# Stage 2 of a graph network: the rows turned in 32x32 blocks on VectorE, two casts moved to ScalarE, the residual's addition moved to VectorE

## What was changed

For groups 2 to 96, VectorE turns the 32x32 blocks of `ar` by one `transpose` into `blocks`, three groups ahead. Four DMAs write the blocks to a table in device memory, each to its place, and one DMA reads them back with channels in the partitions into `staged`; `tH` and `tL` are made from there. Groups 0, 1 and 97 are still turned by TensorE. The casts `rH` of hidden blocks 0 and 2 are done by ScalarE, those of blocks 1 and 3 stay on VectorE. The residual's addition goes from GpSimd to VectorE. The output has two pairs of accumulators in place of one, with `pair[0]`, which held the transposes, as the second. The buffers reused for staging are those of `W1s`, `W2s`, `Ws` and `Ms`; the last two are loaded at the start of stage 3 instead of in stage 1. GpSimd's small copy of the indices is gone, and the loops of stage 2 are written out.

```diff
+    ht_table = nc.dram_tensor("ht_table", (2, QUADS, SQ, KC, QUADS, P), FP32, kind="Internal").ap()
...
-        Ws = sb("Ws", [P, KC, CH])
-        Ms = sb("Ms", [P, KC, CH])
+        WM = sb("WM", [P, 2, KC, CH])
+        Ws, Ms = WM[:, 0, :, :], WM[:, 1, :, :]
...
+        def by_tensor(k):
+
+            return k in (0, 1, NG - 1)
+
...
+        blocks = W2s[:].rearrange("p a b -> p (a b)")
+        staged = [WM[:].rearrange("p a b c -> p (a b c)"), W1s[:].rearrange("p a b -> p (a b)")]
...
-        hT_ps, z_ps, y_ps = pair[0], [pair[1][:, 0, :], pair[1][:, 1, :], pair[2][:, 0, :], pair[2][:, 1, :]], bank
+        hT_ps, z_ps = pair[0], [pair[1][:, 0, :], pair[1][:, 1, :], pair[2][:, 0, :], pair[2][:, 1, :]]
+        y_ps = [[pair[0][:, c, :] for c in range(KC)], [bank[c][:, :] for c in range(KC)]]
...
+            def turned_part(k, c, n):
+
+                if by_tensor(k):
+                    return hT_ps[:, c, 0:n]
+                return staged[k % 2][:, c * GC:(c + 1) * GC].rearrange("p (q t n) -> p t q n", q=QUADS, t=T)
+
+            def nodes_of(part, k):
+
+                return part if by_tensor(k) else part.rearrange("p (t q n) -> p t q n", q=QUADS, t=T)
 
...
+                def load_turned(k):
+                    if not exists(k) or by_tensor(k):
+                        return
+                    if k == 3:
+                        sp.wait_ge(q_made, 1)
+                    sp.wait_ge(ht_out[k % 2], 16 * QUADS * exchanges(k))
+                    after(sp, tl_kept, k - 1)
+                    sp.dma_start(staged[k % 2], ht_table[k % 2].rearrange("b p c q n -> (b p) (c q n)")
+                                 ).then_inc(ht_in[k % 2], 16)
...
+                def store_blocks(k):
+                    if not exists(k) or by_tensor(k):
+                        return
+                    sp.wait_ge(blocks_made, blocks_until(k))
+                    after(sp, ht_in[k % 2], 16 * (exchanges(k) - 1))
+                    for q in range(QUADS):
+                        sp.dma_start(ht_table[k % 2, :, :, :, q, :].rearrange("b p c n -> p c b n"),
+                                     blocks[q * SQ:(q + 1) * SQ, :].rearrange("p (c b n) -> p c b n", c=KC, b=QUADS)
+                                     ).then_inc(ht_out[k % 2], 16)
...
-                        p, n = group_shape(k)
-                        pool.wait_ge(h2n_done, k + 1)
-                        pool.nop(nofuse=True)
-                        pool.tensor_tensor(xbuf(k, s)[0:p, 0:n, :], xbuf(k, s)[0:p, 0:n, :], hr[0:p, h, 0:n, :],
-                                           ALU.add).then_inc(xh2_done, 1)
...
+                def gather(k):
+                    if not exists(k):
+                        return
+                    s = k % AU
+                    p, n = group_shape(k)
+                    if k >= AU:
+                        if by_tensor(k - AU):
+                            pool.wait_ge(t2_made, turns_until(k - AU))
+                        else:
+                            pool.wait_ge(blocks_made, blocks_until(k - AU))
+                    pool.nop(nofuse=True)
+                    pool.memset(ar[0:p, s, 0:n, :], 0.0).then_inc(a2_clear, 1)
+                    pool.wait_ge(a2_clear, k + 1)
+                    pool.nop(nofuse=True)
+                    for j in range(n):
+                        pool.indirect_dma_start(ar[0:p, s, j, :], None, sum_table[:, :],
...
+                def high(k, m):
+                    if not exists(k) or m not in HIGH_BY_ACT:
+                        return
+                    n = columns(k)
+                    after(act, y_made, k - 1)
+                    act.wait_ge(r_kept, k * HC + m + 1)
+                    act.activation(rH[:, k % 2, m, 0:n], r32[:, m, 0:n], ACT.Copy).then_inc(rh_act, 1)
...
+                def keep_high(k):
+                    if not exists(k):
+                        return
                     n = columns(k)
-                    act.wait_ge(t2_made, k + 1)
+                    if by_tensor(k):
+                        act.wait_ge(t2_made, turns_until(k))
+                    else:
+                        act.wait_ge(ht_in[k % 2], 16 * exchanges(k))
                     after(act, z_made, (k - 1) * HC)
                     for c in range(KC):
-                        last = act.activation(tH[:, s, c, 0:n], hT_ps[:, c, 0:n], ACT.Copy)
+                        last = act.activation(nodes_of(tH[:, k % 2, c, 0:n], k), turned_part(k, c, n), ACT.Copy)
                     last.then_inc(th_kept, 1)
 
...
+                def step(k):
+                    keep_y(k - 2)
+                    pieces = norm(k + 3)
+                    hidden(k, 0)
+                    high(k, 0)
+                    keep_high(k + 1)
+                    for piece in pieces[0:2]:
+                        piece()
+                    hidden(k, 1)
+                    for piece in pieces[2:4]:
+                        piece()
+                    hidden(k, 2)
+                    high(k, 2)
...
+                def residual(k):
+                    if not exists(k):
+                        return
+                    p, n = group_shape(k)
+                    dve.wait_ge(h2n_done, k + 1)
+                    dve.tensor_tensor(xbuf(k)[0:p, 0:n, :], xbuf(k)[0:p, 0:n, :], hr[0:p, k % AU, 0:n, :],
+                                      ALU.add).then_inc(xh2_done, 1)
+
+                def turn_blocks(k):
+
+                    if not exists(k) or by_tensor(k):
+                        return
+                    dve.wait_ge(h2_done, k + 1)
+                    if k > 2:
+                        dve.wait_ge(ht_out[(k - 1) % 2], 16 * QUADS * exchanges(k - 1))
+                    dve.transpose(blocks.rearrange("p (b t n) -> p t b n", b=KC * QUADS, t=T),
+                                  ar[:, k % AU, :, :].rearrange("p t (b n) -> p t b n", n=SQ)).then_inc(blocks_made, 1)
...
+                def keep_low(k):
+                    if not exists(k):
+                        return
                     n = columns(k)
                     dve.wait_ge(th_kept, k + 1)
                     for c in range(KC):
-                        last = dve.tensor_tensor(tL[:, s, c, 0:n], hT_ps[:, c, 0:n],
-                                                 tH[:, s, c, 0:n].bitcast(FP32), ALU.subtract)
+                        last = dve.tensor_tensor(nodes_of(tL[:, k % 2, c, 0:n], k), turned_part(k, c, n),
+                                                 nodes_of(tH[:, k % 2, c, 0:n].bitcast(FP32), k), ALU.subtract)
                     last.then_inc(tl_kept, 1)
 
...
+                    else:
+                        dve.wait_ge(rh_kept, k * (HC - len(HIGH_BY_ACT)) +
+                                    sum(1 for i in range(m + 1) if i not in HIGH_BY_ACT))
+                    dve.tensor_tensor(rL[:, k % 2, m, 0:n], r32[:, m, 0:n], rH[:, k % 2, m, 0:n].bitcast(FP32),
                                       ALU.subtract).then_inc(rl_kept, 1)
 
-                def step(at):
-                    stats(back(at, 2), 0)
-                    keep_low(back(at, -1))
-                    stats(back(at, 2), 1)
-                    high(at, 0)
-                    low(at, 0)
-                    high(at, 1)
-                    low(at, 1)
-                    add(back(at, -2))
-                    high(at, 2)
-                    low(at, 2)
-                    high(at, 3)
-                    low(at, 3)
-                    most(at)
...
+                def step(k):
+                    stats(k - 2, 0)
+                    low(k, 0)
+                    stats(k - 2, 1)
+                    high(k, 1)
+                    low(k, 1)
+                    keep_low(k + 1)
+                    add(k + 3)
+                    turn_blocks(k + 3)
+                    low(k, 2)
+                    residual(k + 3)
+                    high(k, 3)
+                    low(k, 3)
+                    most(k)
...
+                add(1)
+                keep_low(0)
+                residual(0)
+                residual(1)
+                residual(2)
+                add(2)
+                turn_blocks(2)
+                for k in range(NG + 2):
+                    step(k)
...
+                def step(k):
+                    if k + 1 < NG - 1:
+                        turn(k + 1)
                     for m in range(HC):
-                        hidden(at, m)
-                        output(back(at, 1), m)
+                        hidden(k, m)
+                        if m == 0 and k + 1 == NG - 1:
+                            turn(k + 1)
```

More of the change, by code:

```diff
@@ L30 @@
 CA = CH + 16
+SQ = 32
+QUADS = P // SQ
 def back(at, lag):
@@ L893, in turn_over @@
             for _ in range(times):
-                pe.matmul(target, ident[:], Ws[:].rearrange("p a b -> p (a b)"), start=True, stop=True)
+                pe.matmul(target, ident[:], W1s[:, 0, :], start=True, stop=True)
         next_phase()
@@ L916, in stays, with exists, turns_until, blocks_until @@
```

(206 more changed lines are left out.)

83 lines of the change are left out of this document (21 added, 62 removed).

## What the kernel has to compute

```python
h = relu(layernorm(x))                                  # rows of 256 channels
msg = relu(h[src] + edge_attr)
agg = zeros_like(h).at[dst].add(msg)
z = (h + agg) @ W1 + b1                                 # 256 -> 512
z = (z - mean(z)) / sqrt(var(z) + EPS) * gamma + beta   # over all nodes
y = relu(z) @ W2 + b2                                   # 512 -> 256
# y is normalized over all nodes, then x1 = x + h + relu(...)
# second layer: x1 + relu(h1 @ W + segment_sum((h1 @ M)[src], dst)), h1 = relu(layernorm(x1))
```

## Where the time went without the edit

| | |
|---|---|
| profiled execution: span | 2446.4 us |
| median of 3 runs | 2449.05 us |
| whole span, busy: TensorE, VectorE, ScalarE, GpSimd | 96%, 84%, 70%, 70% |
| 1000 to 1400 us, busy: TensorE, VectorE, ScalarE, GpSimd | 400.00, 346.72, 246.08, 278.09 us of 400 |
| 1000 to 1400 us: granted TensorE clock, DMA engines' share, rate | 1.00, 0.42, 151 GB/s |
| 620 to 1585 us: VectorE `rL` (L1184) | x326, 225.9 us, mean 693 ns |
| 620 to 1585 us: VectorE `yst` (L1155) | x163, 112.0 us, mean about 688 ns |
| 620 to 1585 us: VectorE `tL` (L1143) | x162, 104.0 us, mean 683 ns |
| 1620 to 2000 us (stage 3): DMA engines' share | 1.00 |

### Its profile

How to read it: one execution, slowest core, us unless ns; L and a number is a source line. 1 busy time by engine, 2 the same in 40 slices (tenths; PEclk the granted TensorE clock), 3 DMA queues, 4 the chain that set the end, 5 groups by cost and what they waited for, 6 DMA issues and landing times. The chain is left out here.

```text
span 2446.4 us, 48745 instructions
## 1 busy us (share of the span) xinstructions
PE 2354.5 (96%) x12271; PEld 2013.5 (82%) x12271; DVE 2052.5 (84%) x5707; ACT 1713.3 (70%) x3449; POOL 1708.5 (70%) x1599
## 2 busy tenths in 40 slices
PE   7999998799999999999999999979999999989997
PEld 6888886588888888888888888858989888969996
DVE  8999997598888888888888888967777777749996
ACT  6999997466666666666666666638888888846664
POOL 5777777577767667767766666717777777767774
PEclk8999999899999999999999999999999999999999
DMA  8888995323444444444444344349999999765662
GB/s 257 283 278 275 278 277 170 124 58 127 152 150 158 163 151 147 146 146 166 153 147 145 145 164 154 141 173 405 405 411 413 413 413 413 294 197 162 173 177 88
DMA packets 242978, 531.73 MB, mean 217 GB/s; under 512 B 53856, under 2 KB 141177, under 8 KB 231442
## 3 DMA queue, kind: packets, MB, share of 16 engines
q1 hardware_dynamic: 182434, 459.36, 51.2%
q0 software_dynamic: 59808, 70.24, 10.2%
q10 hardware_dynamic: 592, 0.54, 0.1%
HBM read 340.23 MB, written 286.84 MB: 256 GB/s over the span
## 5 line engine op out<-in xcount | busy, mean ns | idle before, releaser
L1020 POOL DMA_INDIRECT ar<-sum_table,idx x392 | 462.3, 1179 | 177.6 <-issue 96.5
L1067 ACT ACTIVATE r<-pair,bnC,bnA 128x512 f32<-128x512 f32 x392 | 305.9, 781 | 380.2 <-PE pair L1268 377.7
L1471 POOL DMA_INDIRECT x1d_table<-x1r,slot x392 | 383.8, 979 | 139.8 <-issue 123.9
L1175 DVE CAST rH<-r 128x512 fp32r<-128x512 f32 x392 | 391.0, 997 | 97.7 <-ACT r L1067 97.7
L1694 PE MATMUL pair<-Ws,h1T 128*128 128x256 f32 x1568 | 358.7, 382 | 8.9 <-DVE orr L1602 7.4
L1694 PEld LDWEIGHTS pair<-Ws,h1T 128*128 128x128 f32 x1568 | 290.2, 190 | 52.1 <-issue 14.3
L1284 PE MATMUL bank<-rH,W2h 128*128 128x512 f32 (+1 forms) x784 | 305.6, 390 | 1.8 <-ACT yr L1081 1.8
L1284 PE MATMUL bank<-rL,W2h 128*128 128x512 f32 (+1 forms) x784 | 305.7, 390 | 0.0
L1284 PE MATMUL bank<-rH,W2l 128*128 128x512 f32 (+1 forms) x784 | 305.0, 389 | 0.0
L836 PE MATMUL bank<-hr 128*128 128x257 f32 (+1 forms) x1568 | 274.2, 329 | 9.6 <-ACT hr L535 9.6
L1184 DVE TENSOR_TENSOR rL<-r,rH 128x512 fp32r<-128x512 f32 x392 | 271.1, 691 | 13.5
(11 more groups left out here) (239 smaller groups left out, 5234.1 us busy)
## 6 DMA issues: line engine op xcount, KB each, us to landing
xr<-in_x SPq DMA_DIRECT2D x186, 512.0 KB, 3.9
xy_kept<-xy_table SPq DMA_DIRECT2D x57, 1024.0 KB, 20.7
x_table<-x1r SPq DMA_DIRECT2D x97, 512.0 KB, 19.8
out<-orr SPq DMA_DIRECT2D x97, 512.0 KB
xy_table<-xr SPq DMA_DIRECT2D x89, 512.0 KB, 2.6
xy_table<-yr SPq DMA_DIRECT2D x89, 512.0 KB, 3.3
xyr<-xy_table SPq DMA_DIRECT2D x32, 1024.0 KB, 21.0
sum_table<-e_tot SPq DMA_DIRECT2D x99, 128.0 KB, 4.5
```

The costliest lines, as they stand in the source:

```text
L1020: pool.indirect_dma_start(ar[0:p, s, j, :], None, sum_table[:, :], bass.IndirectOffsetOnAxis(ap=idx[0:p, s, j:j + 1], axis=0), bounds_chec ...
L1067: act.activation(r32[:, m, 0:n], z_ps[m][:, 0:n], ACT.Relu, bias=bnC[:, m:m + 1], scale=bnA[:, m:m + 1]).then_inc(r_kept, 1)
L1175: dve.tensor_copy(rH[:, s, m, 0:n], r32[:, m, 0:n]).then_inc(rh_kept, 1)
L1471: pool.indirect_dma_start(x1d_table[:, :], bass.IndirectOffsetOnAxis(ap=slot[0:p, part, s * T + j:s * T + j + 1], axis=0), x1r[0:p, s, j, ...
```

## Expected

The prediction took TensorE's own work in stage 2 to bound the kernel: 2449 us, less 81 us for transposes removed, plus 6 us for VectorE's longer start and little elsewhere, gives 2374 us, 8 times in 10 within 2355 to 2420.

## On the chip

The edit saved 3.4% of the run time.

The kernel after takes 2367.36 us (median of 4 runs, 2364.99 to 2372.93) against 2449.81 us of the kernel before, also 4 runs: ratio 0.9662, 95% interval 0.9644 to 0.968, 82 us less. The profiled execution's span fell from 2446.4 to 2364.2 us.

What follows compares the result with a forecast made beforehand.

Steps and rivals of the forecast that it cites:

- TensorE's own work set the pace: Stage 2: TensorE never pauses; without eight transposes its period falls from 11.81 to about 10.95 us, 81 us in 95 groups.
- Adds nothing to it; 48 products remain: Stage 2, TensorE: the change gives it no new work; a group's 48 remaining products fill the other 11.02 us.
- VectorE keeps up at 9.9 us a group: Stage 2: VectorE's work falls from 10.6 to 9.9 us a group, residual and block transpose included, under TensorE's 10.95 us.
- The long casts stand behind GpSimd's addition: Stage 2, VectorE: casts of 1003 ns end with GpSimd's 2447 ns addition; once that leaves, each takes 0.42 us.
- The moves were charged as a condition: Stage 2: two casts to ScalarE and the residual to VectorE count in bringing VectorE to 9.9 us, under 10.95 us.
- VectorE's longer start, +6 us: Stage 2's start: two more residuals, an addition and a transpose cost some 5 us; with little elsewhere, 6 us were added.
- The trip through memory: Stage 2: turned rows go through device memory, 1 MB more a group; three groups ahead leaves about a period.

## Looking back

### Why the prediction was right, and the step that it left out

**TensorE's own work set the pace: right.** The prediction said that a group's eight transposes leave TensorE and shorten its period from 11.81 to about 10.95 us, 81 us in 95 groups. The main cause of the 82 us is that these transposes left an engine that never paused: the mean period fell from 11.79 to 10.98 us, and the first-to-last stretch of the hidden products from 1153.1 to 1073.8 us, 79.3 of the 82.2 us of the trace. The two moves of work (two of a group's four casts to ScalarE, the residual's addition from GpSimd to VectorE) without the turning by blocks gave 2448.4 us against 2451.3 us, though VectorE's busy time fell by 18%. Leaving out seven eighths of the transposes in the kernel before, and nothing else, gave 2401.6 us, 50 us less.

**"Adds nothing to it; 48 products remain": the step that was left out.** The prediction took the products to follow each other without a gap once the transposes are gone, and never looked at the accumulators. In the kernel before the transposes stood where ScalarE empties the only pair of output accumulators; without them TensorE reaches the next output product too early. With the transposes cut to one eighth, TensorE's weight loads waited 28.7 us in 880 for it, where the kernel before has no such wait. The kernel after with one pair in place of two took 2392.6 us, 25 us more than with two. Of these, 22 us lie between the first and the last hidden product, and 3.6 us in a first product that came later for a reason that the edit doesn't touch. So the second pair, which the freed transposes' buffer makes possible, is worth 22 to 25 of the 82 us. That the sum came out right was luck in this step: the change happened to bring the pair.

**VectorE keeps up at 9.9 us a group: right.** It measured 9.92 us. The block transpose of 128x1024 elements took 1245 ns, estimated at 1.23 us; the casts 431 ns, put at 0.42 us; ScalarE's casts 633 ns, put at 605. The Trainium skill says in "VectorE: DVE Perf Modes", The three transpose paths, that VectorE turns 32x32 blocks only; the trace agrees in so far as four DMAs of 128 KB a group follow each turn to put the blocks in place.

**The long casts stand behind GpSimd's addition: right, and not only casts.** The prediction took VectorE's casts from 1003 ns down to 0.42 us once GpSimd's addition for the residual leaves. With both moves undone in the kernel after, VectorE's own addition with two inputs from SBUF stood behind it too, 2364 ns in place of 1218, VectorE was busy 98% and the kernel took 2467.0 us. The Trainium skill ("SBUF — State Buffer", SBUF: two separate sides) calls the port pair that VectorE shares with GpSimd an exclusive lock, taken by a VectorE operation in a two-port mode or by one with two SBUF inputs against a GpSimd operation that reads SBUF; the trace agrees, since an addition of 1.22 us that is recorded with 3.88 us ended 1.10 us after GpSimd's. By the recorded starts VectorE's had begun first, at 1001.70 against 1002.08 us, and yet it was the one that waited.

**The moves were charged as a condition, and they are one only together.** The prediction used both moves to bring VectorE under TensorE's period. With all casts on VectorE alone the kernel took 2369.6 us, as the change's 2367.4. With the residual on GpSimd alone it took 2381.7 us, but its mean period from 620 to 1400 us was 10.96 us, as the kernel after's 10.98. About 8 of the 14 us are the stage's start, where TensorE had one wait of 12.0 us in place of 4.9. Either move suffices for the steady part; with neither, the gain turns into a loss, 2467.0 us against 2452.2 of the kernel before.

**VectorE's longer start, +6 us: missed.** The prediction added this for the operations that VectorE does before its first step. From 450 to 500 us TensorE waited 10.7 us for VectorE, against 11.4 us in the kernel before, so the start cost nothing that the traces show. The first hidden product even came 2.4 us earlier (459.4 against 461.8 us), but the same kernel with one accumulator pair, whose edit acts only later, started at 463.0 us, so executions differ by more than that.

**The trip through memory: right in effect.** The prediction sent the turned rows out and back three groups ahead, with about a period of slack. That was tight: ScalarE waited for them in 69 of 80 groups, 127 us in all, at DMA engines 81% busy. TensorE's products waited only 5.6 us for VectorE in 880, the next step behind it.

What stays open: the 0.1 us between the mean period of 10.98 and the 10.88 us of one undisturbed group goes with TensorE's waits for `tL`, 5.6 us and 9.4 us at its weight loads over 80 groups. From 700 to 800 us, without such a wait, it issued 443 products, and from 1200 to 1300 us, with 2.9 us of them, 426; why those groups came late was not looked into. How much shorter the lead of three groups could be wasn't tried.

### What to carry to other kernels

On an engine that never pauses, an operation is worth its issue time times its count, whoever takes it over; relief of the other engines is worth nothing by itself. Before removing it, ask which wait it has been covering: the operations that stood between the last use and the reuse of a buffer hid the time in which that buffer is emptied. And when work is added to an engine whose operations stand behind another's, as VectorE's did behind GpSimd's additions, count it at the duration that it has there: two loads that each fit the slack may not fit it together.

### What the runs showed of the hardware that was not expected

An addition of 128x1024 fp32 elements on VectorE, 1218 ns in the kernel after, is recorded with 3.88 us when GpSimd runs an addition of 2.40 us across it (both moves undone). The wait is counted as VectorE's busy time, so 98% busy was not 98% work. A GpSimd memset across the same kind of addition costs nothing, as in the kernel after:

```profile
1009.07 0.96 POOL L1083 MEMSET ar<- 128x1024 f32 x1 [4.14 <-DVE W2s L1221]
...
1009.45 1.22 DVE L1211 TENSOR_TENSOR xr<-xr,hr 128x1024 f32<-128x1024 f32 x1
```

The block transpose of 128x1024 fp32 elements takes 1245 ns, about as long as an addition of that size. With the DMA engines' share at 0.81 in place of 0.43, a 512 KB load of rows landed after 5.9 us in place of 3.9, and no product was slower (389 ns against 390).
